# Selective scan: decay scanned in place in PSUM, inflow product on GpSimd, states summed by adding DMAs

### Which function is being tuned?

```python
def step(hc, inp):
    d_t, B_t, C_t, u_t_ = inp
    dA = jnp.exp(d_t[..., None] * A)
    hc = dA * hc + (d_t * u_t_)[..., None] * B_t[:, None, :]
    y_t = jnp.einsum('bdn,bn->bd', hc, C_t)
    return (hc, y_t)
h0 = jnp.zeros((b, din, D_STATE), delta.dtype)
...
_, ys = jax.lax.scan(step, h0, xs_scan)
y = ys.transpose(1, 0, 2) + u_c * Dskip
```

```python
attn = jnp.einsum('bhdn,bhdm->bhnm', q, k) * temperature[None]
attn = jax.nn.softmax(attn, axis=-1)
out = jnp.einsum('bhnm,bhdm->bhdn', attn, v)
```

### Which lines change?

Batches 1 to 3: ScalarE writes the decay of a piece (512 tokens) into the PSUM bank, and VectorE scans it there, with the inflow product from SBUF. That product, the product of delta and u, and the first value of y move to GpSimd. The outflow product of VectorE goes to a tile of all three blocks of a state; there are two such tiles, and for each state a DMA issued by GpSimd adds one of them into y, each after the one before has landed. Pieces run through the blocks first and then the halves of a chunk. y is stored by one DMA for a chunk. The first batch runs the same stage without attention units, and `scan_alone` is gone. The core of the diff:

```diff
@@ def scan_alone @@
-def scan_alone(nc, keep, dram):
...
@@ def scan_and_attend @@
-        NS = NST * DB
-        ALL = NS * NTC
         PIECES = TC // BANK
+        PER = DB * PIECES
+        STATES = NST * NTC
+        ALL = STATES * PER
         NG, NU = att.steps, len(units)
+        BCS, HBANKS, DBUS, HCS = 3, 3, 4, 2
...
-            da = ph.sb("da", [128, 3, TC])
-            hc = ph.sb("hc", [128, 3, TC])
-
-
-            h = ph.ps("h", [128, 3, BANK])
-            carry = ph.sb("carry", [128, NS])
+            dbu = ph.sb("dbu", [128, DBUS, BANK])
+            hc = ph.sb("hc", [128, HCS, DB, TC])
+            h = ph.ps("h", [128, HBANKS, BANK])
+            carry = ph.sb("carry", [128, NST * DB])
...
         def place(q):
 
-            s, i = divmod(q, PIECES)
-            return s, slice(i * BANK, (i + 1) * BANK)
+            a, r = divmod(q, PER)
+            half, m = divmod(r, DB)
+            return a // NST, a % NST, m, a, slice(half * BANK, (half + 1) * BANK)
...
         def store_y(sp, j):
-            for m in range(DB):
-                sp.wait_ge(y_done, (NS * (j + 1) - DB + m + 1) * PIECES)
-                sp.dma_start(token("y", j)[:, m, :], y[:, j % 2, m, :]).then_inc(y_stored[j % 2], 16)
+            sp.wait_ge(added, 16 * NST * (j + 1))
+            sp.dma_start(token("y", j), y[:, j % 2, :, :]).then_inc(y_stored[j % 2], 16)
...
             @block.scalar
             def _(act):
-                def decay(s):
-
-                    j, n, m, _ = split(s)
+                def decay(q):
+
+                    j, n, m, _, cols = place(q)
                     if n == 0:
-
                         act.wait_ge(chunk_in[j % 2][m], 32 * (j // 2 + 1))
-                        if j >= 2:
-                            act.wait_ge(y_stored[j % 2], 16 * DB * (j // 2))
-                        act.activation(y[:, j % 2, m, :], du[:, j % 2, m, :], ACT.Copy,
-                                       scale=keep["inner"][:, 2, m:m + 1]).then_inc(y_init, 1)
-                    if s >= 3:
-                        act.wait_ge(h_ready, (s - 2) * PIECES)
-                    act.activation(da[:, s % 3, :], delta[:, j % 2, m, :], ACT.Exp,
+                    if q >= HBANKS:
+                        act.wait_ge(hc_ready, q - HBANKS + 1)
+                        act.wait_ge(carried, q - HBANKS + 1)
+                    act.activation(h[:, q % HBANKS, :], delta[:, j % 2, m, cols], ACT.Exp,
                                    scale=keep["a"][:, m, n:n + 1]).then_inc(da_ready, 1)
...
             @block.gpsimd
             def _(pool):
+                def start_block(j, m):
...
+                    pool.tensor_scalar(y[:, j % 2, m, :], du[:, j % 2, m, :], keep["inner"][:, 2, m:m + 1], None,
+                                       ALU.mult).then_inc(y_init, 1)
...
+                    pool.tensor_tensor(du[:, j % 2, m, :], delta[:, j % 2, m, :], du[:, j % 2, m, :],
+                                       ALU.mult).then_inc(du_done, 1)
+
+                def inflow(q):
+                    j, n, m, a, cols = place(q)
...
+                    if q >= DBUS:
+                        pool.wait_ge(h_ready, q - DBUS + 1)
+                    pool.tensor_tensor(dbu[:, q % DBUS, :], du[:, j % 2, m, cols], bc[:, a % BCS, 0, cols],
+                                       ALU.mult).then_inc(dbu_ready, 1)
+
+                def add_state(a):
+
+                    j = a // NST
+                    pool.wait_ge(hc_ready, PER * (a + 1))
+                    if a >= 1:
+                        pool.wait_ge(added, 16 * a)
+                    pool.dma_start(y[:, j % 2, :, :], hc[:, a % HCS, :, :], accum_op=ALU.add,
+                                   max_dma_last_dim=6144).then_inc(added, 16)
+
...
-                    pool.tensor_tensor(y[:, j % 2, m, cols], y[:, j % 2, m, cols], hc[:, s % 3, cols],
-                                       ALU.add).then_inc(y_done, 1)
+                start_block(0, 0)
+                for q in range(ALL):
+                    if 0 < q < DB:
+                        start_block(0, q)
+                    inflow(q)
+                    a, r = divmod(q, PER)
+                    if r == DBUS - 2 and a >= 1:
+                        add_state(a - 1)
+                    if r == PER - 1 and a % NST >= NST - 1 - DB and a % NST < NST - 1 and a // NST + 1 < NTC:
+                        start_block(a // NST + 1, a % NST - (NST - 1 - DB))
+                add_state(STATES - 1)
...
             @block.vector
             def _(dve):
...
                 def recur(q):
...
-                    dve.tensor_tensor_scan(h[:, q % 3, :], da[:, s % 3, cols], h[:, q % 3, :], carry[:, col:col + 1],
-                                           ALU.mult, ALU.add).then_inc(h_ready, 1)
+                    dve.tensor_tensor_scan(h[:, q % HBANKS, :], h[:, q % HBANKS, :], dbu[:, q % DBUS, :],
+                                           carry[:, col:col + 1], ALU.mult, ALU.add).then_inc(h_ready, 1)
...
                 def outflow(q):
...
-                    if s >= 3:
-                        dve.wait_ge(y_done, q + 1 - 3 * PIECES)
-                    dve.tensor_tensor(hc[:, s % 3, cols], h[:, q % 3, :], bc[:, a % BCS, 1, cols],
+                    if a >= HCS:
+                        dve.wait_ge(added, 16 * (a - HCS + 1))
+                    dve.tensor_tensor(hc[:, a % HCS, m, cols], h[:, q % HBANKS, :], bc[:, a % BCS, 1, cols],
                                       ALU.mult).then_inc(hc_ready, 1)
...
-                inflow(0)
-                for q in range(ALL * PIECES):
+                for q in range(ALL):
                     recur(q)
-                    if q + 1 < ALL * PIECES:
-                        inflow(q + 1)
-                    keep_last(q)
                     if q >= 1:
                         outflow(q - 1)
-                outflow(ALL * PIECES - 1)
+                    keep_last(q)
+                outflow(ALL - 1)
...
@@ def build @@
-        scan_alone(nc, keep, dram)
+        scan_and_attend(nc, keep, dram, None, True, [])
```

More of the change, by code:

```diff
@@ L671, in read_by_scalar @@
         act.activation(*self.sums(i), ACT.Copy).then_inc(self.o_ready, 1)
-def scan_alone(nc, keep, dram):
-    with Phase(nc, "scan") as ph:
-        NS = NST * DB
-        ALL = NS * NTC
[L680 to L689, removed]
-        carry = ph.sb("carry", [128, NS])
[L691 to L706, removed]
-            if j >= 2:
[L708 to L737, removed]
-                        for m in range(DB):
[L739 to L751, removed]
-                    j, n, m, _ = split(s)
[L753 to L769, removed]
-                def decay(s):
[L772 to L819, removed]
-                                           ALU.mult, ALU.add).then_inc(h_ready, 1)
[L822 to L831, removed]
-                    ins = dve.tensor_scalar(skip[:, m, :], keep["ident"][:, :], keep["inner"][:, 2, m:m + 1], None, ALU.mult)
-                ins.then_inc(prepared, 1)
-                dve.wait_ge(prepared, 1)
-                for s in range(-1, ALL + 1):
-                    if s + 1 < ALL:
-                        inflow(s + 1)
-                    if 0 <= s < ALL:
-                        recur(s)
-                    if s >= 1:
-                        outflow(s - 1)
@@ L849, in scan_and_attend @@
         att = Attention(ph, keep, dram, b, units, *((2, 1) if scan else (3, 2)))
-        NS = NST * DB
-        ALL = NS * NTC
         PIECES = TC // BANK
+        PER = DB * PIECES
+        STATES = NST * NTC
+        ALL = STATES * PER
         NG, NU = att.steps, len(units)
+        BCS, HBANKS, DBUS, HCS = 3, 3, 4, 2
         chunk_in = [[ph.sem(f"chunk_in{i}_{m}") for m in range(DB)] for i in range(2)]
         y_stored = [ph.sem(f"y_stored{i}") for i in range(2)]
-        BCS = 3
         bc_in = [ph.sem(f"bc_in{i}") for i in range(BCS)]
@@ L859, in scan_and_attend @@
         dbu_ready, h_ready, hc_ready = ph.sem("dbu_ready"), ph.sem("h_ready"), ph.sem("hc_ready")
-        y_done, carried, cleared = ph.sem("y_done"), ph.sem("carried"), ph.sem("cleared")
+        added, carried, cleared = keep["added"], ph.sem("carried"), ph.sem("cleared")
         if scan:
@@ L865, in scan_and_attend @@
             bc = ph.sb("bc", [128, BCS, 2, TC])
-            da = ph.sb("da", [128, 3, TC])
-            hc = ph.sb("hc", [128, 3, TC])
-            h = ph.ps("h", [128, 3, BANK])
-            carry = ph.sb("carry", [128, NS])
-        swap_at = [min(NST * NTC * (2 * i + 1) // (2 * NU) + BCS, NST * NTC - 1) for i in range(NU)]
-        def split(s):
-            j, r = divmod(s, NS)
-            return j, r // DB, r % DB, s // DB
+            dbu = ph.sb("dbu", [128, DBUS, BANK])
+            hc = ph.sb("hc", [128, HCS, DB, TC])
+            h = ph.ps("h", [128, HBANKS, BANK])
+            carry = ph.sb("carry", [128, NST * DB])
+        swap_at = [min(STATES * (2 * i + 1) // (2 * NU) + BCS, STATES - 1) for i in range(NU)]
         def place(q):
```

(132 more changed lines are left out.)

### Where does the old version spend its time?

The page is one execution under the profiler, slowest core; times in us unless marked ns, Lnnn a source line. Parts: engine busy times, 40 slices in busy tenths (PEclk is TensorE's granted clock), DMA queues, the critical chain, the costliest instruction groups (busy, mean ns, idle before and its releaser), DMA issues. The chain is left out here.

```text
span 8209.7 us, 67107 instructions
## 1 busy us (share of the span) xinstructions
PE 6327.1 (77%) x21324; PEld 1984.9 (24%) x21324; DVE 6251.0 (76%) x7075; ACT 4061.9 (49%) x4132; POOL 1473.4 (18%) x1216
## 2 busy tenths in 40 slices
PE   7566645478888769678888679678888679799998
PEld 2111112222222123222222123222222123222222
DVE  6899988869999978659999978669999888400001
ACT  4222211146777625247777525257777535366663
POOL 0000000004444400004444400004444400000000
PEclk8778766579999989779999889779999889799999
DMA  2322231332332241432332331432332422400002
GB/s 101 123 98 98 85 114 29 80 118 95 109 109 81 86 106 39 122 137 80 108 110 83 96 88 44 117 137 90 106 107 84 122 56 49 105 20 17 9 17 67
DMA packets 273935, 706.11 MB, mean 86 GB/s; under 512 B 116524, under 2 KB 119032, under 8 KB 255192
## 3 DMA queue, kind: packets, MB, share of 16 engines
q1 hardware_dynamic: 248688, 650.03, 26.2%
q10 hardware_dynamic: 24872, 51.61, 2.0%
HBM read 522.23 MB, written 179.31 MB: 85 GB/s over the span
## 5 line engine op out<-in xcount | busy, mean ns | idle before, releaser
L647 ACT ACTIVATE mix_p<-mix_ps_s,keep_temp 128x1024 f32<-128x1024 f32 x1760 | 2061.4, 1196 | 455.5 <-PE mix_ps_s L614 452.0
L614 PE MATMUL mix_ps_s<-mix_q,mix_k 96*128 96x512 f16 x7040 | 1849.9, 386 | 518.7 <-ACT mix_p L647 352.4
L628 PE MATMUL mix_ps_o<-mix_p,mix_v 128*64 128x512 f32 x7040 | 1912.7, 622 | 52.1 <-ACT mix_o L671 45.5
L993 POOL TENSOR_TENSOR mix_y<-mix_y,mix_hc 128x512 f32<-128x512 f32 x1152 | 1458.7, 1266 | 1631.4 <-DVE mix_hc L1049 1631.4
L1035 DVE TENSOR_TENSOR_SCAN mix_ps_h<-mix_da,mix_carry,mix_ps_h 128x512 f32<-128x512 f32 x1152 | 1466.8, 1273 | 1.6 <-ACT mix_da L963 1.2
L614 PEld LDWEIGHTS mix_ps_s<-mix_q,mix_k 96*128 96x128 f16 x7040 | 549.2, 98 | 2410.2 <-issue 1035.5
L963 ACT ACTIVATE mix_da<-mix_delta,keep_a 128x1024 f32<-128x1024 f32 x576 | 661.6, 1149 | 792.0 <-DVE mix_ps_h L1035 791.2
L1022 DVE TENSOR_TENSOR mix_ps_h<-mix_du,mix_bc 128x512 f32<-128x512 f32 x1152 | 908.5, 789 | 1.2
L1546 DVE SCALAR_TENSOR_TENSOR l1pre_qkv<-l1pre_pad,keep_dw,l1pre_qkv 96x2048 f32<-96x2048 f32 x384 | 880.6, 2339 | 3.7
L667 DVE COPY mix_o<-mix_ps_o 113x512 f32<-113x512 f32 x16 | 11.1, 692 | 1035.3 <-PE mix_ps_o L628 1035.3
L764 PE MATMUL scan_ps_y<-scan_hc,keep_ident 128*128 128x512 f32 x768 | 514.5, 806 | 350.3 <-DVE scan_hc L827 350.3
(11 more groups left out here) (175 smaller groups left out, 5231.7 us busy)
## 6 DMA issues: line engine op xcount, KB each, us to landing
mix_bc<-scratch_bc SPq DMA_DIRECT2D x384, 512.0 KB, 4.6
scan_bc<-scratch_bc SPq DMA_DIRECT2D x128, 512.0 KB, 4.7
scratch_u<-l0pre_u_conv SPq DMA_DIRECT2D x12, 2048.0 KB, 6.3
scratch_z<-l0pre_z_silu ACTq DMA_DIRECT2D x12, 2048.0 KB, 6.3
l0post_y_in<-scratch_y SPq DMA_DIRECT2D x24, 1024.0 KB, 6.7
l0post_z_in<-scratch_z SPq DMA_DIRECT2D x24, 1024.0 KB, 8.9
l1pre_inv_b<-scratch_inv SPq DMA_DIRECT2D x32, 768.0 KB, 9.1
mix_delta<-scratch_delta SPq DMA_DIRECT2D x36, 512.0 KB, 8.6
```

The costliest lines, as they stand in the source:

```text
L614: mm = pe.matmul(self.s_ps[:, g % self.s_bufs, cols], self.k[:, kv, t * 128:(t + 1) * 128], self.q[:, qb, part, cols], start=(part == 0), ...
L628: mm = pe.matmul(self.o_ps[half * VROW:(half + 1) * VROW, i % self.o_bufs, :], self.v[:, kv, t, :], self.p[:, g % 3, half * BANK:(half + 1 ...
L647: act.activation(self.p[:, g % 3, :], self.s_ps[:, g % self.s_bufs, :], ACT.Exp, bias=self.keep["temp"][:, 1, h:h + 1], scale=self.keep["t ...
L993: pool.tensor_tensor(y[:, j % 2, m, cols], y[:, j % 2, m, cols], hc[:, s % 3, cols], ALU.add).then_inc(y_done, 1)
```

### What were the times without the change?

| what | value |
|---|---|
| time, median of 3 runs | 8209.96 us (8207.39 to 8218.05) |
| span of the profiled execution | 8209.7 us |
| VectorE busy over the span | 6251.0 us, 76% |
| TensorE busy over the span | 6327.1 us, 77% |
| ScalarE busy over the span | 4061.9 us, 49% |
| GpSimd busy over the span | 1473.4 us, 18% |
| scan of the first batch, from the first product to the last | 232 to 1118 us of the span |
| scan stage of batch 1 | 1829 to 2858 us of the span |
| from 2300 to 2900 us: VectorE, TensorE, ScalarE, GpSimd busy | 576, 477, 391, 276 us of 600 |
| granted TensorE clock there, share of full | 0.95 |
| DMA engines busy there, moved | 0.33, 103 GB/s |

### What did the forecast say?

It took TensorE to bound the stages with attention and the adding DMAs the first batch: 3 x 95 + 50, about 330 us off 8210, gives 7880 us, between 7620 and 8700.

### Faster or slower?

The edit saved 4.5% of the run time.

The kernel takes 7841.4 us, median of four runs (7834.57 to 7845.0), against 8210.86 us before: a ratio of 0.9547, 95% interval [0.9536, 0.9558].

The account below looks back on a forecast made before the run.

Parts of the forecast that it names:

- 95 us off each of three stages with attention: Scan stages of the last three batches: each falls from about 1030 us to 935 us, saving about 95 us.
- 50 off the first batch: First batch, without attention: 885 us before, 64 x 13 = 830 us after, 50 us saved.
- VectorE set the pace of the scan stages: Last three batches: VectorE needs 2.74 us a piece, about 1030 us a stage; without the inflow product, about 770 us.
- TensorE comes next: Stages with attention: after VectorE's relief TensorE is the bound, 2.15 us a step, about 895 us for 416 steps.
- 40 us on top, for ScalarE's tighter couplings: Stages with attention: ScalarE serving three tighter couplings lifts TensorE's about 895 us to 935 us.
- The adding DMA, estimated at 13 us a state: Sum over states: adding 1.5 MB takes about 9.5 us, 13 us with issue and the loads of B and C.
- 935 us for a stage with attention: Scan stage of each of the last three batches after the change: 935 us, from about 1030 us before.
- The strongest way to the other side: All four stages: adds at half rate, 20 us a state, 1280 us each, kernel about 9360 us; slower given 0.34.

### Why was the prediction right, and which of its steps were not?

The forecast was 7880 us between 7620 and 8700, faster with a chance of 0.63; 7841 us was measured. The sum had 95 us off each of three stages with attention and 50 off the first batch; from start to handover they became 110 and 42 us shorter. The main step held, and two others were wrong in opposite directions.

- **VectorE set the pace of the scan stages, and taking the inflow product from it is the gain.** Right, and the main cause of the measured outcome: with this product (384 times some 0.79 us in a stage) put back on VectorE, and all else of the change kept, the kernel took 8316.5 us (one run) instead of 7841.4, slower than the 8210.9 before the change, and the stage of batch 1 went from 904 back to 1019 us (1028 before). The sum by DMA is what makes room for it: with the sum put back on GpSimd beside the product, GpSimd was busy 499.5 of 500 us and the kernel took 8300.4 us.

- **"TensorE comes next", with 2.15 us for an attention step and about 895 us for the 416 steps of a stage.** This step failed. The 2.15 us came from adding the busy times of the score and the weighing matmuls, whose records overlap: counted once, TensorE was busy 845 us in that stage before, 2.03 us a step. With each add cut to 128 of its 3072 columns, TensorE was busy 500 of 500 us at a clock of 1.00 and took 1.98 us a step; 416 steps are 822 us, and that stage took 854 us in all. In its place the chain of adding DMAs sets the pace of the changed stage: one add follows the landing of the one before, 13.6 us a state. The forecast had ranked the adds (64 x 13 = 830 us) behind TensorE (895 us); with TensorE at 822 the order turns around. Leaving out a quarter of TensorE's matmuls took only 19 us off the stage of 904; taking nearly all bytes out of the adds took 50. TensorE is close behind all the same: in the changed stage it was busy 837 us.

- **40 us on top, for ScalarE's tighter couplings.** The forecast gave no row for this term. In the changed stage ScalarE's decay ended 59.6 us of the scan's waiting, but nearly all of the decay's own waiting was for VectorE's outflow product, before which VectorE waited 70 us for adds. How much of it is ScalarE's alone isn't shown.

- **The adding DMA, estimated at 13 us a state with issue and the other loads.** Right in size: in the first batch, from first scan to last outflow product, 64 states took 824 us, 12.9 each, against the 64 x 13 = 830 us forecast; with nearly empty adds that stage fell by 88 us. The estimate took a byte added as two bytes moved. The trace's packets bear that out at the median (2.0 times the time of a plain byte); the mean over all packets, whatever their size and duration, is 1.66 times. The Trainium skill, page "Collectives: The Full Stack", section "The bandwidth ceiling: the fold count and why AG ≠ RS ≠ AR", says of the reduce-scatter of a ring that "it's slower because the add needs **two source reads**"; the trace agrees in direction, with 194 GB/s for added against 321 for plain bytes, but no run here shows that the second read is the reason. The page "DMA: Bandwidth & Descriptors" of the Trainium skill, section "Anatomy of one DMA — SWDGE (gpsimd) path", gives 2.0 us + bytes / 436 GB/s for a DMA issued by GpSimd, which makes 5.6 us here, an estimate for a plain copy; the adds of this case landed in 11.9 us beside the other loads.

- **935 us for a stage with attention.** The scanning was 31 us shorter, 904 us, but the sum had no term for the handover: last add, store of y and reload now stand one behind the other, and the next stage starts 31 us after the last product instead of 17. Over four stages that is 3 x 14 + 12, some 54 us given back. It offset the error in TensorE's step: from start to the next stage's first work it is 935 us. That this meets the forecast to the us is luck.

- **The strongest way to the other side, adds of 20 us a state.** Did not come: they took 13 to 14.

Is the chain slow because the DMA engines are full or because only one add may be under way? In the changed stage of batch 1 the trace's packets show some of both. Of 13.7 us from one add to the next, its packets move for 9.65 us, in which the engines are busy 0.996 of the time; in the 4.04 us from its last packet to the first of the next add they are busy 0.76, with loads. If other adds filled these gaps and nothing else changed, a state would take (9.65 x 0.996 + 4.04 x 0.76) = 12.7 us, an estimate, 1.0 us less. What that would be worth stays open: two adds under way on separate halves of y weren't tried.

### What carries over to other kernels?

When the busiest engine of a stage is relieved, take the bound of the next one from a stretch in which that next engine never waits, or from start to start in the timeline, and not by adding the busy times of its groups of instructions. Work that is handed to the DMA engines has a pace of its own: multiply time to landing plus issue by the number of transfers in a chain, and put the last link of the chain, which nothing hides, into the sum.

### What did the runs show of the hardware?

- An adding DMA of 1536 KB within SBUF took 1.66 times the DMA engines' time for a byte that the plain loads and stores beside it took (194 against 321 GB/s; 2.0 times by the median packet, 479 ns for 6144 bytes against 159 ns for 4096), and landed in 11.5 to 12.8 us beside loads that use a third of these engines.
- GpSimd's products of 512 columns start 1.23 us after one another while adds are under way, though their records show 1657 ns each. Without adds, in the kernel with the sum on GpSimd, products and additions also start every 1.23 us, with records of 1283 ns.
- TensorE's granted clock from 2000 to 2500 us was 1.00 (2.4 GHz) with nearly empty adds, where TensorE was busy all the time. In the changed kernel, where it was busy 470 of 500 us, the mean was 0.98, and with half of the score matmuls left out (411 of 500 us busy) 0.90; there a weighing matmul took 663 ns on the mean of the stage instead of 617.
